# Channel-gated self-attention on eight cores: the last block's sums, its last contexts and two output tiles in another order and on other engines

## The chip, the cores and the metric

The kernel runs on all 8 cores of one Trainium2 chip. Every core runs the same program on its own data: four images, two cores per image, each core answering for one half of its image's positions. Nothing is exchanged between cores. The metric is the device time of the slowest core in microseconds (us). Three runs of the kernel before gave 435.45, 435.48 and 435.87 us.

## The reference, cut to what matters

x is (4, 256, 64, 64), float32: four images, C = 256 channels, N = 64 * 64 = 4096 positions.

```python
x_norm = (x - mean over channels) * rsqrt(variance over channels + 1e-5)
x_flat = x_norm.reshape(B, C, H * W)
correlation = einsum('bcn,bcm->bnm', x_flat, x_flat)
attn = softmax(correlation, axis=-1)
context = einsum('bcm,bnm->bcn', x_flat, attn).reshape(B, C, H, W)
s = mean(context + x, axis=(2, 3))
h = relu(s @ w1.T + b1)
cw = sigmoid(h @ w2.T + b2)
out = x + gamma * (context * cw[:, :, None, None])
```

Each column of context is a weighted sum over all 4096 positions, divided by that column's sum of exponentials. The gate cw needs the mean of the whole context, so no element of the output can be made before the last context is known.

## The kernel before

**Tiles.** A tile is 128 rows by 512 columns of the score matrix (BLK = 512, TPB = 4 tiles of rows to a block). A core owns QB = 4 blocks of columns, 0 to 3, and CH = 2 groups of 128 channels. For each tile TensorE makes the scores (L972; parts already known are transposed in, L978), VectorE subtracts a shift (L743, into t_ring), ScalarE makes the exponentials in float16 (L564, eh_ring) and float32 (L568, e_ring), VectorE the low part, their difference (L751, el_ring), and TensorE multiplies tokens with both parts into two banks of PSUM, one for each channel group (L1004, "context": six matmuls of 512 columns, LAG = 4 tiles behind the scores). At the end of a group of tiles VectorE adds the two banks to cacc (L763). GpSimd adds each tile's exponentials to zsum by an accumulating DMA (L452), except for the last Z_LATE = 2 tiles, which are summed straight from eh_ring and el_ring.

**The end of the kernel.** The last 16 tiles ("own tiles" 0 to 15, four for each block i = 0 to 3) finish the blocks one after the other. For each block i:

- whole_sums(i), VectorE, L790: adds the two copies of zsum, once their DMAs have landed;
- gather_sums(i), TensorE, L1022 and L1027 (G0 to G3 below): column sums as products with one column; for block 3 the late tiles' eh_ring and el_ring are added here, so it waits for the last low part;
- own_sums(i), VectorE, L797 to L806 (O0 to O3): reciprocals, their high and low parts, copied wide into rz_wide; it waits for G;
- spread_sums(i), TensorE, L1035 (S0 to S3): eight matmuls of 128 columns that put the wide reciprocals into a bank;
- normalise_context(i), VectorE, L823 (N0 to N3): scales cacc by them and sums it; two instructions; it waits for S (for block 3 for ScalarE's copy of the bank, z_wide, L592).

Block 3 is normalised without its last group; last_context (L830, two instructions) scales that group straight from PSUM into t_ring, L890 adds it to cacc. L884 and L886 make pool_in from the first sums; TensorE multiplies it with w1 (L1141), then adds the product with the last context's sums (L1145, "h"). ScalarE makes the relu (L594), TensorE the product with w2 (L1150), ScalarE two exponentials (L598), VectorE the gate times gamma (L892 to L897, gcw).

**The output.** y, loaded earlier from xq, is 4 x 2 tiles of 128x512 float32. VectorE makes each out of cacc, gcw and y (L905, eight instructions), and the sync engine (SP) issues one DMA of 256 KB after each (L420) and waits for all.

**What sets the order.** Each engine's program is written out by a loop over the tiles, k, and `after = k - LAG - OWN0` is the number of the own tile whose context is due. An engine does its instructions strictly in this order; a semaphore wait holds all that stand behind it. The order before, with the number of `after`:

- TensorE: context 11, G2 (11); context 12 (12); context 13, S2, G3 (13); context 14 (14); S3, context 15 (15); then L1141, L1145, L1150.
- VectorE: whole_sums(2), low part 14 (11); low part 15, addition to cacc of context 11, O2 (12); whole_sums(3) (13); N2 (14); O3 (15); then N3, L884, L886, last_context, L890.

The two lines of VectorE's loop that fix the places of N2 and O3:

```python
if after > TPB and after % TPB == 2 and after // TPB <= QB - 1:
    normalise_context(after // TPB - 1)
if after == QB * TPB - 1:
    own_sums(QB - 1)
```

Of the kernel before, what the change touches and what calls it, by code (L numbers as in the profile page):

```python
# [9 lines left out]
F16 = mybir.dt.float16  # L10
# [6 lines left out]
P = 128  # L17
# [106 lines left out]
def attention_gate_kernel(nc, xt, xq, gamma, w1t, b1, w2t, b2, out):  # L124
# [31 lines left out]

    Z_LATE = 2
    z_copy, z_prior, newest = {}, {}, {}
# [11 lines left out]
    with ExitStack() as ctx:  # L170
# [64 lines left out]
        rz_pair = sb("rz_pair", [P, 2, TPB], F16)  # L235
        rz_wide = sb("rz_wide", [P, 2, TPB, P], F16)
        w_pair = sb("w_pair", [P, NT, 2], F16)
# [23 lines left out]
        SUM_BANK, MIN_BANK = 7, 6  # L261
        W_COL, H_COL, Z_COL = TPB, TPB + NT, TPB + NT + 1

        def side_bank(i):
# [53 lines left out]
        z_added = [sem(f"z_added{s}") for s in range(E_SLOTS)]  # L318
        pv_done = sem("pv_done")
        acc_done = sem("acc_done")  # L320
        zrow_done = sem("zrow_done")
# [23 lines left out]
        y_done = sem("y_done")  # L345
        cn_last = sem("cn_last")
        y_out = sem("y_out")

# [22 lines left out]

        z_wide = e_ring[:, by_v[-1].v % E_SLOTS, :]

        def copies_by(tile):
# [17 lines left out]
        def _(sp):  # L392
# [23 lines left out]

            for j in range(QB):
                for k in range(CH):
                    wait_apart(sp, (y_done, j * CH + k + 1))
                    sp.dma_start(out[j][:, k], y[:, j, k]).then_inc(y_out, 16)  # L420
            sp.wait_ge(y_out, 16 * CH * QB)

# [48 lines left out]
        def _(act):  # L471
# [125 lines left out]
            for k in range(CH):  # L597
                nc.scalar.activation(ez[:, k:k + 1], ps[:, SIDE, Z_COL + k:Z_COL + k + 1], ACT.Exp, bias=nb2[:, k:k + 1],  # L598
                                     scale=-1.0).then_inc(ez_done, 1)

        @block.vector
        def _(dve):
# [190 lines left out]
            def own_sums(i):  # L793


                dve.wait_ge(zs_done, i + 1)
                nc.vector.reciprocal(rz[:], ps[:, side_bank(i), 0:TPB]).then_inc(rchain, 1)  # L797
                dve.wait_ge(rchain, 3 * i + 1)
                nc.vector.tensor_scalar(rz_pair[:, 0, :], rz[:], float(2.0 ** (ZS - Z_DOWN)), None, ALU.mult).then_inc(rchain, 1)
                dve.wait_ge(rchain, 3 * i + 2)  # L800
                nc.vector.scalar_tensor_tensor(rz_pair[:, 1, :], rz[:], float(2.0 ** (ZS - Z_DOWN)), rz_pair[:, 0, :],
                                               ALU.mult, ALU.subtract).then_inc(rchain, 1)
                dve.wait_ge(rchain, 3 * i + 3)
                if i:
                    dve.wait_ge(zb_done, i)
                nc.vector.tensor_copy(rz_wide[:].rearrange("p a t j -> p (a t) j"),  # L806
                                      rz_pair[:].rearrange("p a t -> p (a t)").unsqueeze(2).broadcast_to([P, 2 * TPB, P])
                                      ).then_inc(rz_done, 1)
# [17 lines left out]
            def last_context():  # L826

                dve.wait_ge(pv_done, by_v[-1].v + 1)
                for k in range(CH):
                    nc.vector.scalar_tensor_tensor(t_ring[:, k, :], ps[:, acc_bank(len(accs) - 1) + k, :], float(2.0 ** -(XS + ZS)),  # L830
                                                   z_wide, ALU.mult, ALU.mult,
                                                   accum_out=csum[:, k, QB:QB + 1]).then_inc(cn_done, 1)
# [6 lines left out]
            for k in range(TURNED, TILES + LAG + 2):  # L839
# [4 lines left out]
                if after >= TPB - 1 and after % TPB == TPB - 1 and after // TPB < QB - 1:  # L844
                    whole_sums(after // TPB)
                if after == QB * TPB - 3:
                    whole_sums(QB - 1)
# [50 lines left out]
            dve.wait_ge(gchain, 6)  # L898
            for j in range(QB):

# [8 lines left out]
        def _(pe):  # L909
# [80 lines left out]
            def context(tile):  # L990
# [11 lines left out]
                for k in range(CH):  # L1002
                    for a, c in ((xTh, eh_ring), (xTl, eh_ring), (xTh, el_ring)):
                        last = nc.tensor.matmul(ps[:, bank + k, :], a[:, tile.row, k * P:(k + 1) * P], c[:, tile.v % RING, :],  # L1004
                                                start=(tile.first and a is xTh and c is eh_ring),
                                                stop=(tile.last and c is el_ring))
                last.then_inc(pv_done, 1)

# [22 lines left out]
            def spread_sums(i):  # L1031
                pe.wait_ge(rz_done, i + 1)
                for t in range(TPB):
                    for a in range(2):
                        last = nc.tensor.matmul(ps[:, side_bank(i), t * P:(t + 1) * P], rz_wide[:, a, t, :], identh[:],  # L1035
                                                start=(a == 0), stop=(a == 1))
# [67 lines left out]
            for k in range(TURNED, TILES + LAG):  # L1104
# [15 lines left out]
                after = k - LAG - OWN0  # L1120
                if k - LAG == TILES - 1:
                    spread_sums(QB - 1)
                done = tiles[k - LAG]
# [10 lines left out]
                if after >= TPB and after % TPB == 1:  # L1134
                    spread_sums(after // TPB - 1)
                if after == QB * TPB - 3:
                    gather_sums(QB - 1)

            pe.wait_ge(pin_done, 1)
            for k in range(CH):  # L1140
                nc.tensor.matmul(ps[0:R, SIDE, H_COL:H_COL + 1], w1T[:, k, :], pool_in[:, k:k + 1],  # L1141
                                 start=(k == 0), stop=False)
            pe.wait_ge(cn_done, (QB + 1) * CH)
            for k in range(CH):
# [4 lines left out]
            for k in range(CH):  # L1149
                last = nc.tensor.matmul(ps[:, SIDE, Z_COL + k:Z_COL + k + 1], w2T[:, k * P:(k + 1) * P], hid[:],  # L1150
                                        start=True, stop=True)
            last.then_inc(z_ps, 1)


# [33 lines left out]
```

## Time and profile before

| | us |
|---|---|
| median of three runs | 435.48 |
| profiled execution, its own time | 435.88 |
| span of its slowest core (7) | 434.0 |
| span of its fastest core (6) | 431.7 |
| TensorE (PE) busy, core 7 | 403.6 (93%) |
| VectorE (DVE) busy | 366.1 (84%) |
| ScalarE (ACT) busy | 287.8 (66%) |
| GpSimd (POOL) busy | 137.1 (32%) |

The span runs from a core's first to its last instruction; 1.88 us of the profiled execution's time lie outside it. Busy shares are means over the whole span: in the last 8 us TensorE is idle and only VectorE and the DMA engines work. In a timeline a matmul's duration runs to its modelled end, which overlaps the next one's start; the distance between two starts tells what TensorE spends (0.215 us for 512 float16 columns at full clock). The granted clock (PEclk) is 1.00 at 2.4 GHz and 0.50 at 1.2 GHz.

### The profile page before, as it was taken

The page shows a single profiled execution, that of the slowest core. Times are in us where ns is not written, and L with a number is a line of the kernel's source. Part 1 is how long each engine was busy: PE and PEld are TensorE (multiplying, and loading weights), DVE is VectorE, ACT ScalarE, POOL GpSimd, SP SyncE. Part 2 cuts the span into 40 slices and gives each one's busy share as a digit, 9 for nine tenths or more (in the row PEclk, how much of TensorE's full clock was granted, in tenths as well). Part 3 has the DMA queues.
Part 4 walks back from the last instruction along what each step waited for, and adds up shares of the span by engine and source line. Part 5 has one row for each costly group of instructions (what it writes and reads, how often), then busy time and mean ns, then how long its engine had stood idle before and what let it go on. Part 6 is the DMA issues. An engine that isn't in the chain of part 4 may idle for free.

```text
span 434.0 us, 7018 instructions; the slowest of 8 cores (431.7 to 434.0 us)
## 1 busy us (share of the span) xinstructions
PE 403.6 (93%) x2222; PEld 204.1 (47%) x2222; DVE 366.1 (84%) x628; ACT 287.8 (66%) x621; POOL 137.1 (32%) x150
## 2 busy tenths in 40 slices
PE   3967979999999999999999999999999999999971
PEld 0213435444445445455454545455455555665541
DVE  3888975788988989999999999999786998548886
ACT  1727896886877786877867777766767876535500
POOL 4555642221313131322223122344153444323200
PEclk9996999999999999999999999999999999999995
DMA  7608994344443444435354452777887788735405
GB/s 217 183 1 128 170 147 79 62 76 72 75 72 69 78 75 72 85 62 96 60 89 74 72 97 50 126 126 129 240 161 137 127 146 145 122 69 96 83 0 193
DMA packets 34581, 45.16 MB, mean 104 GB/s; under 512 B 15792, under 2 KB 15856, under 8 KB 34544
## 3 DMA queue, kind: packets, MB, share of 16 engines
q0 software_dynamic: 18144, 33.04, 44.7%
q1 hardware_dynamic: 16400, 11.67, 10.5%
q8 instruction: 18, 0.29, 0.3%
q14 instruction: 19, 0.16, 0.1%
HBM read 6.42 MB, written 2.10 MB: 20 GB/s over the span
## 4 chain that ended last, share of the span: by engine, by line
PE 62%; DVE 19%; issue 7%; ACT 5%; DMA 4%; POOL 0%; SPq 0%; DVEq 0%; ACTq 0%; POOLq 0%
PE ps L972 28%; PE ps L1004 27%; DVE cacc L763 4%; DMA store<-xt 3%; ACT e_ring L568 3%; PE ps L986 2%; DVE weight L783 2%; DVE keep L642 2%; DVE t_ring L743 2%; DVE el_ring L751 2%; PE ps L978 2%; DMA xl<-xTl 1%; DVE stats L614 1%; ACT eh_ring L564 1%; DVE store L905 1%
## 5 line engine op out<-in xcount | busy, mean ns | idle before, releaser
L452 POOL DMA_DIRECT2D zsum<-e_ring x126 | 109.2, 889 | 251.2 <-ACT e_ring L568 225.3
L743 DVE SCALAR_TENSOR_TENSOR t_ring<-ps,shift 128x512 f32<-128x512 f32 x128 | 87.9, 688 | 38.7 <-PE ps L972 28.3
L972 PE MATMUL ps<-xh 128*128 128x512 f16 (+3 forms) x288 | 105.5, 367 | 6.3 <-issue 2.5
L544 ACT ACTIVATE store<-ps,nbias 128x512 f32<-128x512 f32 x128 | 86.7, 679 | 31.4 <-DVE weight L783 28.9
L972 PE MATMUL ps<-xl,xh 128*128 128x512 f16 (+3 forms) x288 | 105.4, 367 | 0.0
L564 ACT ACTIVATE eh_ring<-t_ring 128x512 f16<-128x512 f32 x128 | 80.5, 629 | 37.4 <-DVE t_ring L743 24.9
L972 PE MATMUL ps<-xh,xl 128*128 128x512 f16 (+3 forms) x288 | 105.2, 366 | 0.0
L751 DVE TENSOR_TENSOR el_ring<-e_ring,eh_ring 128x512 f16<-128x512 f32 x128 | 90.2, 705 | 11.8 <-ACT e_ring L568 11.0
L1004 PE MATMUL ps<-el_ring,xTh 128*128 128x512 f16 x256 | 97.0, 379 | 0.0
L1004 PE MATMUL ps<-eh_ring,xTl 128*128 128x512 f16 x256 | 97.0, 379 | 0.0
L1004 PE MATMUL ps<-eh_ring,xTh 128*128 128x512 f16 x256 | 97.0, 379 | 0.0
L783 DVE SCALAR_TENSOR_TENSOR weight<-store,rz_row,weight 128x512 f32<-128x512 f32 x120 | 89.7, 747 | 0.8
L568 ACT ACTIVATE e_ring<-t_ring 128x512 f32<-128x512 f32 x128 | 78.8, 616 | 0.0
L763 DVE TENSOR_TENSOR cacc<-cacc,ps 128x1024 f32<-128x1024 f32 x43 | 52.3, 1215 | 0.0
L972 PEld LDWEIGHTS ps<-xh 128*128 128x128 f16 x288 | 28.5, 99 | 37.2 <-issue 5.9
L972 PEld LDWEIGHTS ps<-xh,xl 128*128 128x128 f16 x288 | 28.3, 98 | 30.5 <-issue 0.8
L972 PEld LDWEIGHTS ps<-xl,xh 128*128 128x128 f16 x288 | 28.3, 98 | 28.9 <-issue 0.6
L1004 PEld LDWEIGHTS ps<-el_ring,xTh 128*128 128x128 f16 x256 | 25.0, 98 | 30.2
L1004 PEld LDWEIGHTS ps<-eh_ring,xTl 128*128 128x128 f16 x256 | 25.0, 98 | 25.9
L1004 PEld LDWEIGHTS ps<-eh_ring,xTh 128*128 128x128 f16 x256 | 25.1, 98 | 25.6 <-DVE el_ring L751 0.2
L544 ACT ACTIVATION_READ_ACCUMULATOR store<-ps,nbias 128x1 f32 x128 | 24.9, 195 | 0.0
L914 PE MATMUL ps<-store,ones 128*1 128x512 f32 x32 | 17.0, 691 | 7.3 <-DMA store<-xt 7.3
(107 smaller groups left out, 278.8 us busy)
## 6 DMA issues: line engine op xcount, KB each, us to landing
zsum<-e_ring POOLq DMA_DIRECT2D x126, 256.0 KB, 3.3
store<-xt SPq DMA_DIRECT2D x8, 512.0 KB, 11.1
store<-xq SPq DMA_DIRECT2D x4, 512.0 KB, 9.9
out<-store SPq DMA_DIRECT2D x8, 256.0 KB, 2.2
xh<-xTh SPq DMA_TRANSPOSE x6, 4.0
xl<-xTl SPq DMA_TRANSPOSE x6, 3.8
w1T<-w1t SPq DMA_DIRECT2D x1, 64.0 KB, 11.6
w2T<-w2t SPq DMA_DIRECT2D x1, 64.0 KB, 11.1
```

The costliest lines, as they stand in the source:

```text
L452: nc.gpsimd.dma_start(zsum[:, z_copy[v], cols(tile.blk)], e_ring[:, v % E_SLOTS, :], accum_op=ALU.add).then_inc(z_added[v % E_SLOTS], 16)
L544: nc.scalar.activation(store[:, tile.o % EXP_SLOTS, :], ps[:, tile.bank, :], ACT.Exp, bias=nbias[:, n:n + 1], scale=float(2.0 ** (-2 * XS) ...
L564: nc.scalar.activation(eh_ring[:, v % RING, :], t_ring[:, v % EXPONENTS, :], ACT.Exp).then_inc(eh_done, 1)
L568: nc.scalar.activation(e_ring[:, v % E_SLOTS, :], t_ring[:, v % EXPONENTS, :], ACT.Exp).then_inc(e_done, 1)
L642: last = nc.vector.tensor_scalar(to[:, t, :], x_in[:, i, t, :], mv[:, n, 0:1], rs[:, n:n + 1], ALU.subtract, ALU.mult)
L743: nc.vector.scalar_tensor_tensor(t_ring[:, tile.v % EXPONENTS, :], ps[:, tile.bank, :], float(2.0 ** (-2 * XS)), shift[:, cols(tile.blk)], ...
L751: nc.vector.tensor_tensor(el_ring[:, v % RING, :], e_ring[:, v % E_SLOTS, :], eh_ring[:, v % RING, :], ALU.subtract).then_inc(el_done, 1)
L763: nc.vector.tensor_tensor(to, to, ps[:, bank:bank + CH, :], ALU.add).then_inc(acc_done, 1)
L783: nc.vector.scalar_tensor_tensor(to, frm, rz_row[:, g % 2, tile.t:tile.t + 1], to, ALU.mult, ALU.add).then_inc(w_done, 1)
L914: last = nc.tensor.matmul(ps[0:1, SUM_BANK, :], ones[:], x_in[:, i, t:t + CH, :].rearrange("p t c -> p (t c)"), start=(i == 0 and t == 0), ...
L972: last = nc.tensor.matmul(wide(ps[:, slot, new:]), a[:, tile.row, k, :], channels(c, k, tile.blk * TPB + len(kept), TPB - len(kept)), star ...
L1004: last = nc.tensor.matmul(ps[:, bank + k, :], a[:, tile.row, k * P:(k + 1) * P], c[:, tile.v % RING, :], start=(tile.first and a is xTh an ...
```

## The change

- Z_LATE is 3: own tile 13 is no longer added to zsum by a DMA; G3 takes it from eh_ring and el_ring, with two more one-column matmuls for each of its four columns.
- whole_sums(3) on VectorE stands at `after` = 11 (before 13), ahead of the low parts 14 and 15.
- On TensorE G3 stands at `after` = 12 (before 13), and S3 at 13, behind S2 (before ahead of context 15). TensorE's order is context 12, G3, context 13, S2, S3, context 14, context 15. VectorE's order of O2, N2, O3, N3 is as before.
- rz_wide has two buffers; O3 no longer waits for S2, O2 no longer for S1.
- last_context waits for the first channel group's matmuls (pv_first), then for the second's (pv_done).
- Output tiles (0, 0) and (0, 1) are made in PSUM: TensorE multiplies y with the identity in float32 (tokens_first; one ahead of L1141, one between L1141 and L1145), ScalarE makes two diagonal matrices of gcw in a free slot of e_ring, TensorE adds diagonal times cacc, ScalarE copies the bank to y and issues the DMA itself. VectorE and SP do the other six.

Blank lines and unchanged lines are left out of the diff.

```diff
@@ -154,7 +154,7 @@
-    Z_LATE = 2
+    Z_LATE = 3
     z_copy, z_prior, newest = {}, {}, {}
@@ -233,7 +233,7 @@
         rz_pair = sb("rz_pair", [P, 2, TPB], F16)
-        rz_wide = sb("rz_wide", [P, 2, TPB, P], F16)
+        rz_wide = sb("rz_wide", [P, 2, 2, TPB, P], F16)
         w_pair = sb("w_pair", [P, NT, 2], F16)
@@ -260,6 +260,8 @@
+
+        OUT_BANKS = (0, 2)
@@ -317,6 +319,7 @@
         pv_done = sem("pv_done")
+        pv_first = sem("pv_first")
         acc_done = sem("acc_done")
@@ -344,6 +347,10 @@
         cn_last = sem("cn_last")
+        diag_done = sem("diag_done")
+        out_ps = sem("out_ps")
+        y_act = sem("y_act")
+        y_out_act = sem("y_out_act")
         y_out = sem("y_out")
@@ -370,6 +377,7 @@
         z_wide = e_ring[:, by_v[-1].v % E_SLOTS, :]
+        diag = e_ring[:, (by_v[-1].v + 1) % E_SLOTS, 0:CH * P].rearrange("p (k j) -> p k j", k=CH)
@@ -414,11 +422,12 @@
-            for j in range(QB):
+            for j in range(1, QB):
                 for k in range(CH):
-                    wait_apart(sp, (y_done, j * CH + k + 1))
+                    wait_apart(sp, (y_done, (j - 1) * CH + k + 1))
                     sp.dma_start(out[j][:, k], y[:, j, k]).then_inc(y_out, 16)
-            sp.wait_ge(y_out, 16 * CH * QB)
+            sp.wait_ge(y_out, 16 * CH * (QB - 1))
+            sp.wait_ge(y_out_act, 16 * CH)
@@ -597,6 +606,14 @@
                                      scale=-1.0).then_inc(ez_done, 1)
+            act.wait_ge(gchain, 6)
+            for k in range(CH):
+                nc.scalar.mul(diag[:, k, :], identf[:], gcw[:, k:k + 1]).then_inc(diag_done, 1)
+            for k in range(CH):
+                act.wait_ge(out_ps, k + 1)
+                nc.scalar.copy(y[:, 0, k, :], ps[:, OUT_BANKS[k], :]).then_inc(y_act, 1)
+                act.wait_ge(y_act, k + 1)
+                act.dma_start(out[0][:, k], y[:, 0, k]).then_inc(y_out_act, 16)
@@ -801,9 +818,9 @@
                 dve.wait_ge(rchain, 3 * i + 3)
-                if i:
-                    dve.wait_ge(zb_done, i)
-                nc.vector.tensor_copy(rz_wide[:].rearrange("p a t j -> p (a t) j"),
+                if i > 1:
+                    dve.wait_ge(zb_done, i - 1)
+                nc.vector.tensor_copy(rz_wide[:, i % 2].rearrange("p a t j -> p (a t) j"),
                                       rz_pair[:].rearrange("p a t -> p (a t)").unsqueeze(2).broadcast_to([P, 2 * TPB, P])
@@ -825,8 +842,8 @@
-                dve.wait_ge(pv_done, by_v[-1].v + 1)
                 for k in range(CH):
+                    dve.wait_ge(*((pv_done, by_v[-1].v + 1) if k else (pv_first, 1)))
                     nc.vector.scalar_tensor_tensor(t_ring[:, k, :], ps[:, acc_bank(len(accs) - 1) + k, :], float(2.0 ** -(XS + ZS)),
@@ -843,7 +860,7 @@
                     whole_sums(after // TPB)
-                if after == QB * TPB - 3:
+                if after == QB * TPB - 5:
                     whole_sums(QB - 1)
@@ -896,7 +913,7 @@
             dve.wait_ge(gchain, 6)
-            for j in range(QB):
+            for j in range(1, QB):
@@ -1004,6 +1021,8 @@
                                                 stop=(tile.last and c is el_ring))
+                    if tile is by_v[-1] and k == 0:
+                        last.then_inc(pv_first, 1)
                 last.then_inc(pv_done, 1)
@@ -1032,7 +1051,7 @@
                     for a in range(2):
-                        last = nc.tensor.matmul(ps[:, side_bank(i), t * P:(t + 1) * P], rz_wide[:, a, t, :], identh[:],
+                        last = nc.tensor.matmul(ps[:, side_bank(i), t * P:(t + 1) * P], rz_wide[:, i % 2, a, t, :], identh[:],
                                                 start=(a == 0), stop=(a == 1))
@@ -1118,8 +1137,6 @@
                 after = k - LAG - OWN0
-                if k - LAG == TILES - 1:
-                    spread_sums(QB - 1)
                 done = tiles[k - LAG]
@@ -1133,13 +1150,22 @@
                     spread_sums(after // TPB - 1)
+                if after == QB * TPB - 4:
+                    gather_sums(QB - 1)
                 if after == QB * TPB - 3:
-                    gather_sums(QB - 1)
-
+                    spread_sums(QB - 1)
+
+            def tokens_first(k):
+
+                pe.wait_ge(y_ld[0], 16)
+                nc.tensor.matmul(ps[:, OUT_BANKS[k], :], identf[:], y[:, 0, k, :], start=True, stop=False)
+
+            tokens_first(0)
             pe.wait_ge(pin_done, 1)
...
                                  start=(k == 0), stop=False)
+            tokens_first(1)
             pe.wait_ge(cn_done, (QB + 1) * CH)
@@ -1150,6 +1176,10 @@
             last.then_inc(z_ps, 1)
+            for k in range(CH):
+                pe.wait_ge(diag_done, k + 1)
+                nc.tensor.matmul(ps[:, OUT_BANKS[k], :], diag[:, k, :], cacc[:, k, cols(0)], start=False, stop=True
+                                 ).then_inc(out_ps, 1)
```

## Rows read from the trace of the kernel before

**Rows 1.** Page of the slowest core: its span, and GpSimd's accumulating transfer.

```profile
span 434.0 us, 7018 instructions; the slowest of 8 cores (431.7 to 434.0 us)
...
zsum<-e_ring POOLq DMA_DIRECT2D x126, 256.0 KB, 3.3
```

**Rows 2.** Cores: span in us and mean granted TensorE clock of each.

```profile
core 0: 433.6 us, clock 0.981
...
core 7: 434.0 us, clock 0.979
```

**Rows 3.** Chain that ended last, core 7: start us, us, what.

```profile
417.23 0.19 DVE rz L797
...
418.60 0.63 PE ps L1035 x8
419.26 0.59 ACT e_ring L592
...
419.88 1.32 DVE cacc L823 x4
...
421.58 1.23 DVE t_ring L830 x4
...
422.86 0.60 PE ps L1145 x4
```

**Rows 4.** Timeline of core 7: start us, us, engine, line, op [idle before <-releaser].

```profile
405.39 0.86 POOL L452 DMA_DIRECT2D zsum<-e_ring  x1 [3.32 <-ACT e_ring L568]
...
410.54 0.68 DVE L790 TENSOR_TENSOR zsum<-zsum 128x512 f32<-128x512 f32 x1
...
412.20 0.38 PE L1004 MATMUL ps<-eh_ring,xTh 128*128 128x512 f16 x1
...
413.49 0.38 PE L1004 MATMUL ps<-eh_ring,xTh 128*128 128x512 f16 x1
...
415.15 0.62 PE L1035 MATMUL ps<-identh,rz_wide 128*128 128x128 f16 x8 [0.20 <-DVE rz_wide L806]
...
415.74 0.38 PE L1022 MATMUL ps<-zones,zsum 128*128 128x1 f32 x2
...
417.06 0.38 PE L1004 MATMUL ps<-eh_ring,xTh 128*128 128x512 f16 x1
...
419.06 0.38 PE L1004 MATMUL ps<-eh_ring,xTh 128*128 128x512 f16 x1
...
421.64 0.39 PE L1141 MATMUL ps<-pool_in,w1T 128*64 128x1 f32 x4 [1.12 <-DVE pool_in L886]
```

**Rows 5.** Timeline of core 7, TensorE alone, at the kernel's start.

```profile
19.09 7.03 PE L914 MATMUL ps<-store,ones 128*1 128x512 f32 x16
...
28.86 0.38 PE L972 MATMUL ps<-xh 128*128 128x512 f16 x1 [2.52 <-issue]
```

**Rows 6.** Windows, core 0: us; busy of PE, PEld, DVE, ACT, POOL; PEclk; DMA share, GB/s.

```profile
27.00:28.00 1.00, 0.00 (x0) 0.00 (x0) 0.86 (x5) 0.00 (x0) 0.00 (x0) 0.86 0.00 0
...
31.00:32.00 1.00, 1.00 (x6) 0.44 (x4) 0.39 (x1) 1.00 (x3) 1.00 (x1) 0.94 0.00 0
```

**Rows 7.** The same windows, core 7.

```profile
27.00:28.00 1.00, 0.00 (x0) 0.00 (x0) 0.93 (x6) 0.00 (x0) 0.25 (x1) 1.00 0.00 0
```

**Rows 8.** Timeline of TensorE, core 0, in the same gap.

```profile
28.09 0.59 PE L972 MATMUL ps<-xh 128*128 128x512 f16 x1 [2.42 <-issue]
```

**Rows 9.** Timeline of core 3, the kernel's tail.

```profile
421.81 0.39 PE L1145 MATMUL ps<-csum,w1T 128*64 128x1 f32 x4 [0.83 <-DVE t_ring L830]
...
424.31 2.08 DVE L905 SCALAR_TENSOR_TENSOR store<-cacc,gcw,store 128x512 f32<-128x512 f32 x3
```

**Rows 10.** Window of 1 us within core 7's output: PEclk, DMA share, GB/s last.

```profile
429.00:430.00 1.00, 0.00 (x0) 0.00 (x0) 1.00 (x3) 0.00 (x0) 0.00 (x0) 0.50 1.02 385
```

**Rows 11.** Timelines of VectorE: output products, core 0 and then core 7.

```profile
424.47 5.39 DVE L905 SCALAR_TENSOR_TENSOR store<-cacc,gcw,store 128x512 f32<-128x512 f32 x8
...
425.95 5.39 DVE L905 SCALAR_TENSOR_TENSOR store<-cacc,gcw,store 128x512 f32<-128x512 f32 x8
```


## The prediction

> **What bounds the kernel now.** I read four views in this order. The page gives the span of the slowest core, 434.0 us [rows 1]; the profiled execution took 435.88 us, so 1.88 us lie outside the span. The median of the three plain runs is 435.48 us, 0.40 under it; I sum in the frame of the profile and take 0.3 to 0.4 off at the end. The cores view puts core 7 last, core 0 only 0.4 before it [rows 2], so a delay that strikes a few cores counts in full. The diff touches only the last 30 us, so I then read the chain of waits from 417 us on [rows 3] and the timeline for what runs beside it [rows 4].
>
> The chain: reciprocals of block 3's sums (O3) start at 417.23, TensorE spreads them (S3) at 418.60, ScalarE copies the wide sums at 419.26, VectorE normalises block 3 (N3) from 419.88, then scales the last context from 421.58 (with two tiny operations on pool_in before it), the h product follows at 422.86 and the first output product at 425.95 [rows 11]. TensorE isn't late: its last context starts at 419.06, lasts 1.29 like that of 412.20 to 413.49, and ends near 420.5, before VectorE wants it. The last 8 us are output, below.
>
> **The change, part by part.** Own tiles 12 to 15 are the last four. G2 and G3 gather sums (L1022), S2 and S3 spread them (L1035), N2 and N3 normalise (L823), O2 and O3 make reciprocals wide (L797 to L806).
>
> 1. Order on TensorE. Before: context 12, context 13, S2, G3, context 14, S3, context 15. After: context 12, G3, context 13, S2, S3, context 14, context 15. VectorE's order is not changed: O2, N2, O3. This is the point of the whole case. O3 stands behind N2, N2 waits for S2, and S2 now stands behind G3. So S3 can't be early, and the two contexts queue behind it.
>
> G3 starts when context 12 is through, at 413.49. It took 415.74 to 417.06, 1.32, and has eight more one-column products; spaced 0.02 to 0.03 like their neighbours they add 0.2. Context 13 adds 1.29: S2 starts at 413.49 + 1.32 + 0.20 + 1.29 = 416.30, where it started at 415.15 [rows 4]. From a spread's start to its reader is 0.66 (418.60 to 419.26), N2 is 1.32 like N3, and O3 to S3 is 1.37 (417.23 to 418.60) [rows 3]. S3 starts at 416.30 + 0.66 + 1.32 + 1.37 = 419.65, not 418.60: 1.05 later. Before, N2 ran beside G3; now it stands in the chain, and that is the loss.
>
> 2. The block's sum on VectorE (L790) moves ahead of two low parts, and the third late tile drops one accumulating transfer on GpSimd's queue. L790 takes 0.68 at most; it pushes the low parts, context 11's addition and O2 by 0.3 to 0.7, which S2's new wait behind G3 (1.15) covers. Without that cover it would cost those 0.3 to 0.7. The sum's new wait is for tile 12's transfer, issued at 405.39 and landed 3.3 later [rows 1, 4], 2 us before it is wanted: nothing.
>
> 3. The last context in halves. VectorE comes to it 1.05 later, at 422.6. S3 at 419.65, its eight products 0.46 (418.60 to 419.06), then twelve of 0.215: the first half is through near 422.2, the second near 422.9 with the second product due at 423.2. Value nothing before and after. The second rz_wide buffer is worth nothing too: its wait is met as long as N2 precedes O3.
>
> 4. Two token products on TensorE. They are f32, 128x512. Such a product is two instructions, and 16 instructions took 7.03 us, 0.43 each [rows 5]: 0.86 a product at full clock. TensorE runs in order, so after context 15 it does product 0, the four small instructions on pool_in (about 0.3 [rows 4]), product 1, and only then the h product, which the chain needs. From S3: 0.46 + 2.58 + 0.86 + 0.3 + 0.86 = 5.06, so h can start at 424.71. VectorE has its input ready 4.26 after S3 (418.60 to 422.86), at 423.91. TensorE is late by 0.80: bounds 0 (both products inside waits) and 1.72 (neither).
>
> 5. The clock in the tail gives something back. From the h product to the first output product core 7 took 422.86 to 425.95, 3.09, at the low clock; core 3, whose clock was still high, 421.81 to 424.31, 2.50 [rows 3, 9]. Dense work now runs to 424.7, so core 7 gains 0.59. Core 0 was at full clock there already and gains nothing. Core 7's output starts at 425.95 + 1.05 + 0.80 - 0.59 = 427.21.
>
> 6. The output. VectorE makes 8 tiles in 5.39, 0.66 each [rows 11], and now only 6, which looks like 1.33 less. But 8 tiles are 2.10 MB, and core 7's 16 DMA engines show a share of 1.02 at 385 GB/s in the stretch of the output [rows 10]: 0.68 a tile, 5.45 in all, more than VectorE needs. The first tile comes no earlier, the bytes are the same, so the end stays where the DMA puts it. On core 0 it is worse: its output starts at 424.47 and its span ends at 433.6, 9.1 later, where core 7 needs 8.05. ScalarE's second tile has three operations of 0.3 to 0.9 and an issue ahead of it and is issued some 3.5 to 4.8 after the weights, before the DMA has drained six tiles. Bounds: 1.33 less and 0.3 more; I take 0.
> The Trainium skill ("DMA: Bandwidth & Descriptors", Issuing engines are not separate DMA queues) says that transfers issued from the scalar, sync or gpsimd engine end up on the same 16 DMA engines, and that several issuers save only issue time. By that rule ScalarE's issues gain nothing; if a second issuer brought its own engines, up to 1.33 would go. The trace shows one issuer at a share of 1.02 and can't show two.
>
> Sum with the clock held: core 7 427.21 + 8.05 (434.0 less 425.95) = 435.3; core 0 424.47 + 1.05 + 0.80 + 9.13 = 435.4. Span +1.4, time 437.3 in the profile's frame, 436.9 against the median.
>
> 7. The clock in the gap. TensorE has nothing between S2's end (416.92) and S3 (419.65): 2.7 us idle in front of contexts 14 and 15. The trace has a gap to compare: near 25 to 29 us each core idles 2.4 to 2.5 us. On core 0 the granted clock fell in it, from 1.00 to 0.50 at 27.7, and came back at 31.1 (the shares 0.86 and 0.94 of two windows, mixed of 1.00 and 0.50) [rows 6, 8]; cores 1, 3 and 4 fell too, in the gap or within 1.1 us after it. Cores 2, 5, 6 and 7 kept it through this gap (core 7: 1.00) [rows 5, 7]. My gap is longer, so half of the cores or more should fall. The low stretch there lasted 3.4; at 1.2 GHz in place of 2.4, 2.8 to 3.4 us of it in dense work cost TensorE's queue 1.4 to 1.7 on top of the 5.06 above, and nothing absorbs it, as TensorE is already late at h. I take 1.5: span 434.0 + 1.3 + 1.5 = 436.8, 438.7 in the profile's frame and 438.3 against the median. With four cores (0, 3, 5, 7) within 0.8 of the last, at least one will fall.
>
> **Rivals.**
> A, the clock holds on the late cores: only items 1 to 5: 436.9. For it: four of eight cores kept it in the early gap. Against: that gap was shorter, and one core is enough.
> B, the token products hide, and the clock holds: item 4 costs 0. Then 435.48 + 1.05 - 0.59 is 435.9 on core 7 and 436.5 on core 0; no change to 0.2% slower. For it: pool_in is ready early. Against: contexts 14 and 15 end at 422.7, so the products have only 1.2 before h is due.
> C, faster: the output is bound by VectorE's instructions rather than by the DMA, and 6 tiles in place of 8 take 1.33 off. It decides if the rest costs under 0.4, so item 4 has to hide too: 435.48 + 1.05 - 0.59 - 1.33 = 434.6 on core 7. Against: the share of 1.02 and 9.1 on core 0.
> D, the change does what it says: the wide sums are there before context 14. It can't while O3 stands behind N2 on VectorE. It would give 1.3 less on N3's start, near 434.
>
> **How the numbers follow.** Forecast (items 1 to 7) 0.59: 438.3. A 0.21, B 0.10, C and D 0.07 together; 0.03 for worse, a low clock through S3 as well, 440. The forecast's own bounds are 437.4 (fall late, 0.6) and 439.6 (token products at the low clock too). The range takes in A and goes to 439.8: 436.4 to 439.8. A measurement of this kernel can't tell less than about 0.2%, 0.9 us, from no change. Faster is C and D, 0.07; within is B, 0.10; slower is the forecast, A and worse, 0.83.
>
> **What would show it.** In the profile after: S2 following context 13 at about 416.3; VectorE idle before N2 about 1.5, released by L1035; TensorE idle 2.7 before S3, released by rz_wide; S3 at 419.6 or later; contexts 14 and 15 behind it, with matmul steps of 0.43 in place of 0.215 on some cores; two f32 products each side of the pool_in product and no idle time of TensorE before h; a DMA share near 1 through the whole output with six VectorE products in 4.1. Item 1 is wrong if S3 comes before 419; item 4, if h starts the moment VectorE ends the last context; item 6, if from the first output product to the end is under 7.5; item 7, if no core shows 0.50 between 418 and 424.

## The result and the profile after

The changed kernel is slower: the ratio of its runs to those of the kernel before is 1.0064, 95% interval 1.0047 to 1.0081. On the scale of 435.48 us that is 438.27 us, 437.5 to 439.0 by the interval; two runs took 438.45 and 438.67 us, and the profiled execution is the second of them. Three more runs took 461 to 483 us, with cores of one die (0 to 3 or 4 to 7) at a lower granted clock than the others throughout, which befalls single runs of the kernel before as well; every ratio here and below leaves such runs out.

The page of the slowest core, its span and the first line of busy times, answers to [rows 1]; TensorE is busy 5.8 us longer than on the slowest core before.

```profile
span 436.9 us, 7048 instructions; the slowest of 8 cores (433.8 to 436.9 us)
...
PE 409.4 (94%) x2238; PEld 205.5 (47%) x2238; DVE 364.7 (83%) x626; ACT 289.8 (66%) x625; POOL 136.6 (31%) x149
```

The cores view answers to [rows 2].

```profile
core 0: 436.9 us, clock 0.983
...
core 3: 435.5 us, clock 0.983
...
core 7: 434.6 us, clock 0.988
```

Core 0 stands alone, 1.4 us behind the next, and core 7, the last before, is in the middle. The chain that ended last, on core 0 (start us, us, what), answers to [rows 3]. In this kernel L1054 is the spread (S), L840 the normalising (N2 here), L814 to L823 the reciprocals (O3), L1021 the contexts, L1161 the token products, L1166 the pool_in product and L1171 the h product.

```profile
414.86 0.46 PE ps L1054 x8
...
415.34 1.30 DVE cacc L840 x4
416.64 0.10 DVE rz L814
...
417.18 0.70 DVE rz_wide L823
...
417.93 0.81 PE ps L1054 x8
418.74 4.08 PE ps L1021 x12
422.82 0.86 PE ps L1161 x2
423.67 0.32 PE ps L1166 x4
424.00 1.05 PE ps L1161 x2
425.05 0.34 PE ps L1171 x4
```

The lines follow one another with hardly a break: S2, N2, O3, S3, twelve matmuls of contexts 14 and 15 in 4.08 us, token product 0, pool_in, token product 1, h. Nothing of this chain is VectorE's last context any more. The timeline of the same core answers to [rows 4, 11]; L1041 is the gathering (G2, then G3).

```profile
409.78 1.05 PE L1041 MATMUL ps<-zones,zsum 128*128 128x1 f32 x8 [0.54 <-DVE zsum L807]
...
411.99 0.28 PE L1041 MATMUL ps<-zones,zsum 128*128 128x1 f32 x2
...
413.40 0.38 PE L1021 MATMUL ps<-eh_ring,xTh 128*128 128x512 f16 x1
...
414.69 0.61 PE L1054 MATMUL ps<-identh,rz_wide 128*128 128x128 f16 x8
415.34 0.69 DVE L840 SCALAR_TENSOR_TENSOR cacc<-cacc,ps 128x512 f32<-128x512 f32 x1 [1.45 <-PE ps L1054]
...
417.93 0.81 PE L1054 MATMUL ps<-identh,rz_wide 128*128 128x128 f16 x8 [2.63 <-DVE rz_wide L823]
...
424.98 0.39 PE L1171 MATMUL ps<-csum,w1T 128*64 128x1 f32 x4
...
427.48 4.06 DVE L922 SCALAR_TENSOR_TENSOR store<-cacc,gcw,store 128x512 f32<-128x512 f32 x6
```

S2 comes 4.91 after G2 (409.78 to 414.69), where it was 3.87 (411.28 to 415.15). N2 waited 1.45 for it. S3 waited 2.63 for O3. h starts 7.05 after S3. The windows of core 0 through that wait answer to [rows 6, 7]; the columns are the same, PEclk the third number from the end.

```profile
417.00:418.00 1.00, 0.07 (x2) 0.08 (x3) 0.84 (x2) 0.00 (x0) 0.00 (x0) 1.00 0.00 0
418.00:419.00 1.00, 1.00 (x10) 0.72 (x11) 0.00 (x0) 0.23 (x1) 0.00 (x0) 0.61 0.00 0
419.00:420.00 1.00, 1.00 (x4) 0.41 (x3) 0.61 (x1) 0.36 (x1) 0.00 (x0) 0.50 0.00 0
...
421.00:422.00 1.00, 1.00 (x4) 0.40 (x3) 0.10 (x1) 0.00 (x0) 0.00 (x0) 0.69 0.00 0
```

The granted clock falls at 418.2 (0.61 is a mean of 1.00 and 0.50), 2.9 us after S2 ends and 0.3 us after TensorE got work again, and is back at 421.6. On core 7 it held; its S3 and h:

```profile
418.49 0.62 PE L1054 MATMUL ps<-identh,rz_wide 128*128 128x128 f16 x8 [2.62 <-DVE rz_wide L823]
...
423.87 0.39 PE L1171 MATMUL ps<-csum,w1T 128*64 128x1 f32 x4
```

Distances between two events of one core tell more here than start times, since the cores reach G2 up to 2 us apart, in another order in each execution. From timeline rows such as these, for all eight cores of each profiled execution:

| us | before | after |
|---|---|---|
| G2 to S2 | 3.85 to 3.87 | 4.90 to 4.91 |
| S2 to S3 | 3.45 to 3.47 | 3.23 to 3.24 |
| S3 to h, clock held | 4.25 to 4.26 | 5.37 to 5.38 |
| S3 to h, clock fell after S2 | none | 7.05 (cores 0, 3) |
| h to first output product | 2.49 to 3.10 | 2.49 to 2.50 |
| first output product to the end, mean of 8 (range) | 8.83 (8.05 to 9.42) | 8.86 (8.24 to 9.42) |

### The profile page after: what moved, and what is told of

Read it like the earlier page. It is cut to its first block, busy times and chain, and to the rows that moved or that the text cites. A ratio compares the mean times of both kernels' runs of the same rounds, so it can differ in the third digit from the quotient of the medians.

```text
span 436.9 us, 7048 instructions; the slowest of 8 cores (433.8 to 436.9 us)
## 1 busy us (share of the span) xinstructions
PE 409.4 (94%) x2238; PEld 205.5 (47%) x2238; DVE 364.7 (83%) x626; ACT 289.8 (66%) x625; POOL 136.6 (31%) x149
## 4 chain that ended last, share of the span: by engine, by line
PE 64%; DVE 19%; issue 7%; ACT 5%; DMA 3%; POOL 1%; ACTq 0%; DVEq 0%; SPq 0%; POOLq 0%
PE ps L989 28%; PE ps L1021 28%; DVE cacc L780 3%; PE ps L1003 2%; ACT e_ring L577 2%; DVE weight L800 2%; DVE keep L659 2%; DVE stats L631 2%; DVE t_ring L760 2%; DVE el_ring L768 2%; DMA store<-xt 2%; PE ps L995 1%; DMA xl<-xTl 1%; ACT eh_ring L573 1%; PE ps L1041 1%
## 5 line engine op out<-in xcount | busy, mean ns | idle before, releaser
L1021 PE MATMUL ps<-eh_ring,xTh 128*128 128x512 f16 x256 | 97.8, 382 | 0.0
L1021 PE MATMUL ps<-eh_ring,xTl 128*128 128x512 f16 x256 | 97.6, 381 | 0.0
L1021 PE MATMUL ps<-el_ring,xTh 128*128 128x512 f16 x256 | 97.5, 381 | 0.0
L1021 PEld LDWEIGHTS ps<-el_ring,xTh 128*128 128x128 f16 x256 | 25.2, 98 | 30.7 <-issue 0.8
L1021 PEld LDWEIGHTS ps<-eh_ring,xTl 128*128 128x128 f16 x256 | 25.2, 98 | 26.2 <-issue 0.6
L1021 PEld LDWEIGHTS ps<-eh_ring,xTh 128*128 128x128 f16 x256 | 25.3, 99 | 25.9 <-issue 0.5
L563 ACT COPY keep<-ps 128x512 f32<-128x512 f32 x24 | 14.1, 587 | 13.4 <-DVE t_ring L760 13.0
```

Source lines behind the costliest of these rows:

```text
L563: nc.scalar.copy(s_mem[:, tile.pair % 2, tile.t, :], ps[:, tile.bank, :]).then_inc(copy_done, 1)
```

## The experiments

Ratios are against the kernel before, run on the same chip; "scale" is the ratio times 435.48. The last distance of the table above is called the output's length. Distances come from one profiled execution of each kernel, on all eight cores.

**order_only.** The output part undone (three places of the edit).

```diff
...
-            tokens_first(0)
...
-            tokens_first(1)
...
-            for j in range(1, QB):
+            for j in range(QB):
```

> The changed kernel with its output part undone: all eight output tiles by VectorE and the sync engine, no token products on TensorE; the order of the sums, the contexts and the halves stays. Theory (O3 stands behind N2 on VectorE, N2 waits for S2 behind G3): S3 is still some 2.6 us after S2 and 1.0 us later than in the kernel before; h is not held by token products, so it starts when VectorE ends the last context, 4.26 after S3, on a core whose clock holds, and about 1 us later on a core whose clock falls in the gap. Time 436.3 to 437.0, about 436.7. Rival (the order costs nothing, the token products and the output are all of the loss): 435.5.

Measured 1.0040 (1.0027 to 1.0053), scale 437.2: slower already without the output part, 0.2 more than the upper end expected (436.3 to 437.0). S3 is 8.14 after G2 on every core (7.32 before). Timeline of TensorE, core 0 and then core 2 (L1045 the spread, L1012 contexts, L1155 h):

```profile
418.31 0.62 PE L1045 MATMUL ps<-identh,rz_wide 128*128 128x128 f16 x8 [2.62 <-DVE rz_wide L814]
...
422.56 0.39 PE L1155 MATMUL ps<-csum,w1T 128*64 128x1 f32 x4 [0.72 <-DVE t_ring L838]
```

```profile
417.95 1.03 PE L1045 MATMUL ps<-identh,rz_wide 128*128 128x128 f16 x8 [2.62 <-DVE rz_wide L814]
...
419.20 0.63 PE L1012 MATMUL ps<-eh_ring,xTl 128*128 128x512 f16 x1
...
423.61 0.39 PE L1155 MATMUL ps<-csum,w1T 128*64 128x1 f32 x4 [0.47 <-DVE t_ring L838]
```

On core 0 h starts 4.25 after S3, as in the kernel before: VectorE's end. On core 2 the clock fell, steps are 0.43, and it is 5.66. That was so on five of eight cores (5.47 to 5.69, so 1.2 to 1.4 for the clock), against two of eight in the profiled execution of the changed kernel. The rival, that the order costs nothing, is out. From h to the first output product it is 2.49 to 2.50 on all cores, as in the changed kernel, and the output's length is 9.11 on average, against 8.86 there.

**output_only.** The kernel before with the output part alone (two places of the edit).

```diff
...
+            tokens_first(0)
             pe.wait_ge(pin_done, 1)
...
+            tokens_first(1)
             pe.wait_ge(cn_done, (QB + 1) * CH)
```

> The kernel before with the output part alone: two token products on TensorE around the pool_in product, two output tiles by TensorE and ScalarE. Theory (the DMA sets the output's length; TensorE is free after context 15 at 420.4 and h is due at 422.9): the products end near 422.7 to 423.0, h is held 0 to 0.2, the clock stays high to h and gives 0 to 0.6 back on cores that had lost it, the output's length doesn't change. Time 435.2 to 436.0, about 435.6. Rival (VectorE's products set the output's length): 434.3. Rival (the second issuer makes the output longer): 436 and more, with the distance from the first output product to the end over 9.4 on core 0.

Measured 0.9986 (0.9977 to 0.9995), scale 434.9: a small gain, 0.3 below the lower end expected, though the interval (434.5 to 435.3) reaches into that range.

```profile
418.83 1.02 PE L1157 MATMUL ps<-store,identf 128*128 128x512 f32 x2
420.11 0.39 PE L1162 MATMUL ps<-pool_in,w1T 128*64 128x1 f32 x4 [0.26 <-DVE pool_in L901]
420.43 1.13 PE L1157 MATMUL ps<-store,identf 128*128 128x512 f32 x2
421.48 0.39 PE L1167 MATMUL ps<-csum,w1T 128*64 128x1 f32 x4
```

The first token product runs in TensorE's free time; the second ends as h becomes due, so h starts 4.41 after S3 on all cores, 0.15 late. From h to the first output product all eight cores take 2.49 to 2.50, against a mean of 2.75 in the kernel before, where the granted clock fell on some cores as early as h; here it falls, where it does, only once the product with w2 has begun. So the same lines that cost 1.1 in the changed kernel cost 0.15 here. What they cost depends on whether TensorE is ahead of VectorE at that place.

**o3_first.** One move on VectorE.

```diff
+                if after == QB * TPB - 3:
+                    own_sums(QB - 1)
                 if after > TPB and after % TPB == 2 and after // TPB <= QB - 1:
                     normalise_context(after // TPB - 1)
-                if after == QB * TPB - 1:
-                    own_sums(QB - 1)
```

> The changed kernel with one move: O3 ahead of N2 on VectorE. Theory: S3 follows S2 at once, the 2.6 us gap on TensorE is gone, the clock holds on all cores, N3 is over before context 15 ends; TensorE's queue with its token products then sets h, some 10.9 us after G2 starts (11.6 in the kernel before, 15.2 in the changed one on core 0). Time about 434.8. Rival (S3 is late for another reason: G3 ahead of context 13 or the sum moved on VectorE): S3 still 1 us or more after S2, time 437 to 438.

Measured 0.9960 (0.9947 to 0.9973), scale 433.7.

```profile
414.88 1.10 PE L1054 MATMUL ps<-identh,rz_wide 128*128 128x128 f16 x16
...
418.40 1.02 PE L1161 MATMUL ps<-store,identf 128*128 128x512 f32 x2
...
420.73 0.39 PE L1171 MATMUL ps<-csum,w1T 128*64 128x1 f32 x4
```

S2 and S3 are one run of 16 matmuls, where 3.24 lay between their starts. The clock held on all eight cores, with the twelve context matmuls at steps of 0.215. From G2 to h it is 10.76 (4.91 to S2, 5.85 from there; expected 10.9). S3 is the second half of the run of 16 and starts 0.46 after S2, so it is 5.37 after G2, where it was 7.32 in the kernel before. Moving four instructions on VectorE turned 1.0064 into 0.9960, 4.5 us (on core 0, G2 to h, 2.77 up to S3 and 1.67 for the clock), with G3, the block's sum and the token products where the change had put them. The rival, that S3 is late for one of those, is out. The total was 1.1 better than expected. 434.8 is 435.48 less the gain up to h alone, 11.6 to 10.9; measured it is 11.58 to 10.76, and the way from h to the first output product, which the sum left out, is 2.50 on all cores where the last core before had 3.09. Together that gives 434.1, and the output is 0.2 shorter on average.

**filled.** Eleven further matmuls in the gap.

```diff
                 if after == QB * TPB - 3:
+                    for i in range(11):
+                        nc.tensor.matmul(ps[:, OUT_BANKS[i % 2], :], xTh[:, 0, 0:P], eh_ring[:, by_v[-1].v % RING, :],
+                                         start=True, stop=True)
                     spread_sums(QB - 1)
```

> The changed kernel with eleven further float16 products of 512 columns on TensorE between S2 and S3, into the two output banks, which are overwritten later: TensorE is busy through the gap and S3's place is not moved (11 x 0.215 = 2.4 of the 2.6 us). Theory (the idle gap lets the clock fall on some cores, 2 of 8 in the changed kernel and 5 of 8 with the order alone, and the slowest core is one of those): the twelve matmuls of contexts 14 and 15 take 2.6 on all eight cores, h starts 5.4 after S3 on all of them and never 7.05, S3 still 8.1 after G2; the time falls by 1.0 to 1.6 against the changed kernel, to about 437.0. Rival (the clock falls for another reason, or the slow cores aren't what sets the time): 438.3 as before and some cores at 7.05.

Measured 1.0032 (1.0018 to 1.0045), scale 436.9.

```profile
415.14 0.61 PE L1054 MATMUL ps<-identh,rz_wide 128*128 128x128 f16 x8
415.59 2.54 PE L1157 MATMUL ps<-eh_ring,xTh 128*128 128x512 f16 x11
418.38 0.62 PE L1054 MATMUL ps<-identh,rz_wide 128*128 128x128 f16 x8 [0.25 <-DVE rz_wide L823]
...
423.75 0.39 PE L1174 MATMUL ps<-csum,w1T 128*64 128x1 f32 x4
```

S3 is still 8.15 after G2, but h starts 5.37 or 5.38 after it on all eight cores, none at 7.05. Work that computes nothing of use made the kernel 1.4 us faster than the changed one (436.3 to 437.4 by the interval, against 437.5 to 439.0). So the idle 2.6 us let the clock fall, and the cores on which it fell set the time.

**tokens_in_gap.** The token products themselves as the filling.

```diff
                 if after == QB * TPB - 3:
+                    tokens_first(0)
+                    tokens_first(1)
                     spread_sums(QB - 1)
...
-            tokens_first(0)
...
-            tokens_first(1)
```

> The changed kernel with both token products moved from behind context 15 into the gap between S2 and S3. Theory: they take 2.0 of the 2.6 us, so they fill the gap for the clock as well and leave TensorE's queue ahead of h; S3 stays 8.1 after G2, h starts 4.26 after S3 (VectorE's own end) on all cores, against 5.38 and 7.05. Time about 435.9, which is the loss of S3's lateness alone (0.8) less what the clock gives back after h (0 to 0.6). Rival (the token products cost by what they do elsewhere, at the output): no better than 437.

Measured 1.0005 (0.9995 to 1.0015), scale 435.7, no difference from the kernel before. Core 7:

```profile
417.24 1.94 PE L1031 MATMUL ps<-store,identf 128*128 128x512 f32 x4
420.02 0.62 PE L1059 MATMUL ps<-identh,rz_wide 128*128 128x128 f16 x8 [0.85 <-DVE rz_wide L823]
...
424.27 0.39 PE L1171 MATMUL ps<-csum,w1T 128*64 128x1 f32 x4 [0.72 <-DVE t_ring L847]
```

h starts 4.25 after S3 on all eight cores. The clock's part (filled) and the queue's part (5.38 to 4.25) are gone; S3's lateness of 0.82 stays, and the shorter way from h to the gate gives back part of it.

**skip_two.** Two products fewer on VectorE, the same bytes.

```diff
                 for k in range(CH):
+                    if j == QB - 1:
+                        dve.wait_ge(y_done, (QB - 1) * CH + k)
+                        dve.sem_inc(y_done, 1)
+                        continue
                     nc.vector.scalar_tensor_tensor(y[:, j, k, :], cacc[:, k, cols(j)], gcw[:, k:k + 1], y[:, j, k, :],
```

> The kernel before without the last two of VectorE's eight output products; the eight transfers stay, so the last two output tiles hold x alone: the gated context is left out of them. VectorE is done 1.33 us sooner, the bytes are the same. Theory (the 16 DMA engines set the output's length): from the first output product to the end the same, 8.8 on average over the cores, 0 to 0.2 less; time 435.3 to 435.5. Rival (VectorE sets it, as the output part of the change supposes): 1.3 less, 434.1.

Measured 0.9995 (0.9986 to 1.0005), scale 435.3. VectorE's output products are now six in 4.06, not eight in 5.39:

```profile
423.92 4.06 DVE L909 SCALAR_TENSOR_TENSOR store<-cacc,gcw,store 128x512 f32<-128x512 f32 x6
```

The output's length is 9.08 on average (8.82 to 9.43), not less than 8.83. VectorE isn't what the output waits for.

**half_bytes.** The other side of it: the same products, half the bytes.

```diff
-                    sp.dma_start(out[j][:, k], y[:, j, k]).then_inc(y_out, 16)
+                    sp.dma_start(out[j][:, k, 0:BLK // 2], y[:, j, k, 0:BLK // 2]).then_inc(y_out, 16)
```

> The kernel before with each of the eight output transfers cut to the first 256 of its 512 columns: the second half of every output tile isn't written, VectorE's eight products are unchanged. Theory (the DMA engines set the output's length at 0.68 us a tile, a hair over VectorE's 0.66, and more where cores collide): with half the bytes VectorE sets it, its last product ends 5.4 after the first starts and the last transfer lands 1.8 to 2.2 later, so 7.2 to 7.6 from first product to end on every core, against 8.05 to 9.4 in the kernel before; time 434.2 to 434.9, 1.0 less or so. Rival (VectorE sets it already): 435.5 and a length as before.

Measured 0.9968 (0.9955 to 0.9980), scale 434.1. A window of core 7 within the output (DMA share and GB/s last):

```profile
426.00:427.00 1.00, 0.00 (x0) 0.00 (x0) 1.00 (x3) 0.00 (x0) 0.00 (x0) 0.50 0.65 224
```

The DMA engines are 0.65 busy, and the output's length is 7.7 to 7.8 on all eight cores. That is the length that VectorE and a last transfer of half the size set; what the kernel before has above it, 0.3 on the best core and 1.7 on the worst, comes with the other half of the bytes. On the best core, 7, the second half of the last transfer alone would take that 0.3 (128 KB at 385 GB/s [rows 10], an estimate), so there VectorE and the DMA engines run level, as 0.66 and 0.68 a tile said; on the others the DMA engines are the limit. A length of 7.7 was a little over the 7.2 to 7.6 expected.

**o3_first_no_out and o3_late_token**, and both again on one chip. The first is o3_first with the output part undone; the second is o3_first with this:

```diff
-            tokens_first(1)
             pe.wait_ge(cn_done, (QB + 1) * CH)
...
             last.then_inc(z_ps, 1)
+            tokens_first(1)
```

> The changed kernel with O3 ahead of N2 and the output part undone. Theory: without token products VectorE's chain sets h, some 9.7 us after G2 starts, 1.9 less than in the kernel before; the output's length is that of the kernel before. Time about 433.6, 1.2 less than with the output part. Rival (the output part gains by taking two products from VectorE): this one is the slower of the two.

> The changed kernel with O3 ahead of N2, and the second token product moved behind the product with w2, where TensorE waits 1.6 us for the gate. Theory: the first product (0.95) and the pool_in product end before VectorE ends the last context, so h starts 4.84 after S3 as in the kernel without the output part, not 5.85; 1.0 less per core than with O3 first alone. Time 433.2 to 433.6, the same as without the output part, or 0.2 below it if the output gets a little shorter by it. Rival (the output part costs 0.5 by more than its token products): 434.1, as with O3 first alone.

> The kernel with O3 ahead of N2 and the output part undone, once more, beside the one with the late token product. If the DMA alone sets the output's length: 433.1 to 433.4, no further than 0.2 from the other one. Otherwise 0.3 to 0.6 slower than it.

> The kernel with O3 ahead of N2 and the second token product behind the product with w2, once more, on the same chip as the one without the output part, since the two stood 0.3 us apart in different sets of runs with overlapping intervals. If the output part helps where its products stand in nobody's way, it is 0.3 to 0.6 faster than the kernel without the output part; if the DMA alone sets the output's length, the two are within 0.2 of one another, near 433.1 to 433.4.

| | ratio (95%) | scale | S2 to h | output's length, mean of 8 |
|---|---|---|---|---|
| o3_first | 0.9960 (0.9947 to 0.9973) | 433.7 | 5.85 | 8.63 |
| o3_first_no_out | 0.9950 (0.9937 to 0.9963) | 433.3 | 4.84 | 8.91 |
| o3_no_out_2, the same kernel | 0.9953 (0.9941 to 0.9966) | 433.4 | 4.84 | 9.09 |
| o3_late_token | 0.9943 (0.9922 to 0.9964) | 433.0 | 4.84 | 8.32 |
| o3_late_token_2, the same kernel | 0.9937 (0.9924 to 0.9950) | 432.7 | 4.84 | 8.28 |

The column counts from S2, the first of the 16 spread matmuls; where the expectations write 4.84 or 5.85 after S3 it is this distance, and S3 itself starts 0.46 later. In o3_first_no_out h waits for VectorE (L1045 the spread, L1155 h; core 3):

```profile
414.81 1.09 PE L1045 MATMUL ps<-identh,rz_wide 128*128 128x128 f16 x16
...
419.65 0.39 PE L1155 MATMUL ps<-csum,w1T 128*64 128x1 f32 x4 [0.83 <-DVE t_ring L838]
```

Without the output part o3_first was expected to gain 1.2 and gained 0.4, with overlapping intervals, though h comes 1.0 earlier; the output is 0.3 longer. Timeline of TensorE in o3_late_token_2, core 2 (L1170 is h, the second L1161 the moved product):

```profile
414.86 1.10 PE L1054 MATMUL ps<-identh,rz_wide 128*128 128x128 f16 x16
...
418.38 1.02 PE L1161 MATMUL ps<-store,identf 128*128 128x512 f32 x2
...
419.70 0.39 PE L1170 MATMUL ps<-csum,w1T 128*64 128x1 f32 x4
...
420.97 1.13 PE L1161 MATMUL ps<-store,identf 128*128 128x512 f32 x2
```

The second token product runs at 420.97 in the wait for the gate, and h is back at VectorE's own end. This is the fastest kernel of the study, 2.7 us below the kernel before. Against o3_no_out_2, on the same chip and against the same runs of the kernel before, it is 0.6 ahead (medians 432.98 and 433.62). The intervals of the two ratios overlap, but the slowest of its five runs (433.20) is faster than the fastest of the other's (433.45), and the pair before it, on two chips, differs the same way (433.0 and 433.3). The difference lies in the output's length, as their S2 to h is equal. So the output part does help, once its products delay nothing. Windows of core 0 within the output of o3_no_out_2:

```profile
424.00:425.00 1.00, 0.00 (x0) 0.00 (x0) 1.00 (x2) 0.00 (x0) 0.00 (x0) 0.50 1.05 389
...
426.00:427.00 1.00, 0.00 (x0) 0.00 (x0) 0.61 (x1) 0.00 (x0) 0.00 (x0) 0.50 1.04 268
...
428.00:429.00 1.00, 0.00 (x0) 0.00 (x0) 0.00 (x0) 0.00 (x0) 0.00 (x0) 0.50 1.07 219
```

The share stays at 1.04 and over while the rate falls from 389 to 268 and 219 GB/s: the engines are occupied but move less, which core 0 of the kernel before shows as well (211 at a share of 1.08). Among the windows of 1 us with a share of 0.9 and over, every core of o3_no_out_2 has one under 300 GB/s; in o3_late_token_2 the lowest on any core is 346. What makes the dips rarer was not tried: the two kernels differ in the issuer of two transfers, in their place in the order and in two products of VectorE, and skip_two rules out only that fewer products of VectorE do it by themselves. The same difference shows, smaller, in the other pairs of one order with and without the output part: 8.86 and 9.11 (changed kernel, order_only), 8.75 and 8.83 (output_only, before), 8.63 and 8.91 (o3_first, o3_first_no_out), each from one execution.

## Why the prediction was right, and where it was off

The forecast was 438.3, the measured ratio gives 438.27, inside the range. The agreement is partly luck, since several terms were off in opposite senses. On core 0 the forecast adds 3.35 to the span (1.05 + 0.80 + 1.5), and it grew by 3.3, from 433.6 to 436.9: 0.82 up to S3, 2.80 from S3 to h (4.25 to 7.05), 0.29 in the output (9.13 to 9.42), and 0.63 less because this core reached G2 at 409.78 in that execution and at 410.41 in the one before. The last two are chance, and without them core 0 would have ended 0.3 later.

- Item 1, S3 late because O3 stays behind N2, N2 behind S2, S2 behind G3: shown, by o3_first undoing just the first link. The size was forecast at 1.05 and measured 0.82 (8.14 less 7.32). G3 with its eight further products took 1.41 (411.99 to 413.40), not 1.52, and from N2's start to O3's it was 1.22, not 1.32: I had taken the length of N3 in the chain, whose end overlaps the next instruction.
- Item 2, the moved sum: covered as said. On core 7 O2 started 2.79 after G2, where it was 2.50, and S2 didn't wait for it, as it came straight behind context 13; N2 waited 1.45 for S2 ("about 1.5").
- Item 3, the halves: worth nothing in the changed kernel. On core 0, where the clock fell, VectorE did wait 1.11 for the first half, but h was set by TensorE's queue anyway. "Nothing" leaves out the low clock: without token products, on core 2 of order_only, VectorE started on the first half at 422.21, before the last matmul had started (422.44), and h waited for VectorE.
- Item 4, the token products: the mechanism holds (order_only has 4.25 to 4.26 from S3 to h, the changed kernel 5.38 at the same clock). The lateness was forecast at 0.80 and is 1.12 to 1.13: the products take 0.95 and 1.05, not 0.86. The 0.43 an instruction that I took was from a row of one-column weights; here each instruction brings a 128 x 128 float32 weight. That the weight is the reason was not tried.
- Item 5, the shorter way from h to the gate: 2.49 to 2.50 on all cores, as forecast (2.50). The token products aren't needed for it: order_only has the same without them, with its contexts ending later than before.
- Item 6, the output's length: forecast as unchanged, and it is against the kernel before (8.83 and 8.86); skip_two and half_bytes show that the DMA is its limit on all cores but the best. But "the end stays where the DMA puts it" was too strong as a rule: the DMA's time itself varied, with means from 8.3 to 9.1 between kernels of the same bytes. Against order_only, its own order without the output part, the changed kernel is 0.25 shorter, and o3_late_token_2 gained 0.6 from the output part. By the Trainium skill ("DMA: Bandwidth & Descriptors", Issuing engines are not separate DMA queues) a second issuer saves issue time alone. No run here has the second issuer by itself, so these gains neither bear that out nor go against it; their cause stays open.
- Item 7, the clock: it costs 1.67 on a core (7.05 less 5.38), forecast 1.5. It fell on two of eight cores, where I wrote half or more; with the order alone it was five of eight. The argument that one late core is enough held: core 0 was the one. On the other, core 3, which reached G2 at 408.64, the span is 435.5.
- "With four cores (0, 3, 5, 7) within 0.8 of the last": core 1 is a fifth (433.3 and 434.0), and which core is last was taken as a property of the core. It isn't: G2 starts between 408.6 and 410.4 in the profile after, with the cores in another order than before. The sign set for item 1 shows what that does: it was to be wrong if S3 came before 419, and S3 comes before 419 on every core, at 418.49 on core 7. That core reached G2 at 410.35 and not at 411.28; with this 0.93 put back S2 is at 416.18 (forecast 416.30) and S3 at 419.42. The sign should have been a distance: S3 8.14 after G2, where it was 7.32. Sums over distances, with the spread of the cores put on top, are sounder than a sum on the core that was last.

Of the rivals, A (the clock holds) is what filled built: 436.9, the number forecast for A. B (products hidden, clock held) is tokens_in_gap: 435.7, where 435.9 to 436.5 was written; the 436.5 is 0.4 too high by its own terms, as core 0 ended 0.4 before core 7. D couldn't happen as written; o3_first and o3_late_token made it happen, 433.7 and 432.7. C is refuted by skip_two: 1.33 less work for VectorE left the output as long.

## What to carry to other kernels

When a step is moved ahead on one engine, follow its inputs to every engine that feeds it: unless the producers move too (here four instructions of VectorE, kept behind a wait for a spread that had itself been pushed back), the early place only holds up what stands behind it. Extra work in an in-order queue costs by its place: the same two products cost 1.1, 1.0, 0.15 or nothing ahead of h (changed kernel, o3_first, output_only, o3_late_token), depending on whether their engine was the late one there. And a wait on TensorE can cost twice, by itself and by the clock afterwards, and with eight cores the time is that of the core that fell.

## What the runs showed of the hardware

- An idle stretch of 2.6 us of TensorE between dense stretches let the granted clock fall on two of eight cores in one profiled execution and on five of eight in another kernel with the same gap; filled with matmuls (filled, or tokens_in_gap with 0.85 us still idle) it fell on none. On core 0 the fall itself came 2.9 us after the last work, when the new work had just begun, and the clock was low for 3.4 us.
- Float32 products of 128 x 512 with a 128 x 128 weight took 0.95 and 1.05 us at full clock (distance to the next instruction's start), where the one-column ones of the kernel's start took 0.86.
- Writing 2.10 MB a core, with all eight cores writing, took between 8.05 and 9.6 us from the first product on. In windows of 1 us with the engines' share at 0.96 and over, the rate was mostly 350 to 390 GB/s, and 211 at the lowest (core 0 of the kernel before, share 1.08). With half the bytes all cores took 7.7 to 7.8.
